# Moving a residual add from VectorE to GpSimd and a norm's statistics behind a row's rounding

**Profile.** The page is one execution under the profiler, slowest core; times in us unless marked ns, Lnnn a source line. Parts: engine busy times, 40 slices in busy tenths (PEclk is TensorE's granted clock), DMA queues, the critical chain, the costliest instruction groups (busy, mean ns, idle before and its releaser), DMA issues.

```text
span 2266.9 us, 51035 instructions
## 1 busy us (share of the span) xinstructions
PE 2145.0 (95%) x14272; PEld 1400.7 (62%) x14272; DVE 2077.6 (92%) x3238; ACT 1338.2 (59%) x2800; POOL 1246.6 (55%) x1805
## 2 busy tenths in 40 slices
PE   4546999999999999999999999999999999999997
PEld 2334666666666666666666666666666666666654
DVE  7878999999999999999999999999999999999885
ACT  5866656665666566656665666566656665666311
POOL 5525566555655655565556655565656556555431
PEclk8667999999999999999999999999999999999999
DMA  7310222232222222321222222222222222222222
GB/s 230 115 52 24 59 50 52 77 69 51 52 77 64 55 51 61 83 55 48 63 64 69 57 60 64 69 56 61 64 50 69 65 65 48 70 66 59 45 56 47
DMA packets 302456, 146.89 MB, mean 65 GB/s; under 512 B 266928, under 2 KB 266928, under 8 KB 301112
## 3 DMA queue, kind: packets, MB, share of 16 engines
q1 hardware_dynamic: 295200, 143.01, 25.5%
q10 hardware_dynamic: 6944, 0.29, 0.2%
HBM read 63.47 MB, written 16.86 MB: 35 GB/s over the span
## 4 chain that ended last, share of the span: by engine, by line
PE 85%; DVE 6%; issue 3%; ACT 3%; POOL 2%; DMA 1%; DVEq 0%; SPq 0%; POOLq 0%; ACTq 0%
PE bank L1261 58%; PE bank L1376 19%; PE bank L1277 7%; PE bank L281 1%; ACT w_gu L582 1%; POOL h2l L569 1%; ACT before L304 1%; DVE amax L362 1%; DVE tq L370 0%; ACT mixed L304 0%; POOL mixed L872 0%; DVE nq L372 0%; DVE amax L402 0%; DMA tab<-in_L_ffn_w_up_dram 0%; DVE h L1205 0%
## 5 line engine op out<-in xcount | busy, mean ns | idle before, releaser
L1261 PE MATMUL bank<-w_gu,xT 128*128 128x352 f16 x5952 | 900.4, 313 | 13.4 <-DMA xT<-hxl 10.7
L1261 PEld LDWEIGHTS bank<-w_gu,xT 128*128 128x128 f16 x5952 | 582.0, 98 | 330.3 <-DMA xT<-hxl 11.1
L1261 PE MATMUL bank<-mixed,w_pr 128*128 128x256 f16 x4608 | 517.9, 274 | 14.7 <-POOL mixed L872 14.7
L1261 PEld LDWEIGHTS bank<-mixed,w_pr 128*128 128x128 f16 x4608 | 452.8, 98 | 82.8 <-issue 15.4
L1376 PE MATMUL bank<-w_dn,h2T 128*128 128x512 f16 x2112 | 468.6, 380 | 6.1 <-DMA h2T<-h2l 6.0
L1376 PEld LDWEIGHTS bank<-w_dn,h2T 128*128 128x128 f16 x2112 | 206.5, 98 | 244.0 <-DMA h2T<-h2l 9.1
L432 POOL TENSOR_SCALAR st<-st 128x1 f32<-128x1 f32 x128 | 118.1, 923 | 307.0 <-DVE st L428 303.7
L304 ACT ACTIVATE before<-bank,a_before 128x128 f32<-128x128 f32 x768 | 275.7, 482 | 16.4 <-ACT before L297 12.8
L304 ACT ACTIVATE mixed<-bank,a_now 128x128 f32<-128x128 f32 x768 | 278.9, 548 | 0.0
L382 ACT ACTIVATE sq<-h 128x704 bf16<-128x704 f32 x128 | 100.8, 788 | 300.9 <-DVE h L368 300.7
L969 ACT ACTIVATE sg<-bank 128x352 f32<-128x352 f32 x256 | 118.3, 463 | 267.8 <-PE bank L1261 266.8
(11 more groups left out here) (117 smaller groups left out, 3128.3 us busy)
## 6 DMA issues: line engine op xcount, KB each, us to landing
xa<-in_L_attn_x_dram SPq DMA_DIRECT2D x64, 256.0 KB, 2.7
x<-in_L_attn_x_dram SPq DMA_DIRECT2D x64, 256.0 KB, 2.9
out_dram<-x SPq DMA_DIRECT2D x64, 256.0 KB, 2.1
tab<-mod_dram SPq DMA_DIRECT2D x8, 1024.0 KB, 4.4
w_dn<-in_L_wmod_dram SPq DMA_DIRECT2D x4, 1024.0 KB, 7.3
h2T<-h2l SPq DMA_TRANSPOSE x256, 2.8
tab<-in_L_ffn_w_gate_dram SPq DMA_DIRECT2D x11, 256.0 KB, 2.9
tab<-in_L_ffn_w_up_dram SPq DMA_DIRECT2D x11, 256.0 KB, 3.5
```

The costliest lines, as they stand in the source:

```text
L1261: last = nc.tensor.matmul(out, left[k][a], right[k][b], start=(k == 0 and i == 0), stop=(k == n - 1 and i == 2))
```

**Timings so far.**

| | before |
|---|---|
| median of 3 runs | 2270.93 us |
| the profiled execution: its own time, its span | 2268.67 us, 2266.9 us |
| PE, PEld busy | 2145.0 us (95%), 1400.7 us (62%) |
| DVE busy | 2077.6 us (92%) |
| ACT, POOL busy | 1338.2 us (59%), 1246.6 us (55%) |
| chain that ended last | PE 85%, DVE 6%, issue 3%, ACT 3%, POOL 2%, DMA 1% |
| mean granted TensorE clock | 0.974 of full |

**Computes.**

```python
h = _layernorm(x, axis=-1) * (1 + ca) + sa
x = x + ga * _L0_attn_ref(h, ...)            # k, v, r, a scan over time, then Wo and the bias bo
h = _layernorm(x, axis=-1) * (1 + cb) + sb
x = x + gb * _L0_ffn_ref(h, ...)             # fp4_linear gate and up (512 -> 1408), silu, fp4_linear down
```

**Patch.** GpSimd adds the attention output (`attn`, in the buffer `ekv`) to the residual tile `x2`, behind its scale parts of the hidden values' second half; a new semaphore `res_p` tells VectorE. VectorE takes the statistics from `x2` after `finish_row` and no longer ahead of it. In the steps that `ends` names (the last four) the row is rounded elsewhere, as before.

```diff
--- before.py
+++ after.py
@@ -143,7 +143,7 @@
         wkv_v = sem("wkv_v")
         rwh_s, rwl_p = sem("rwh_s"), sem("rwl_p")
         o_t, o_v, o_p, o_s = sem("o_t"), sem("o_v"), sem("o_p"), sem("o_s")
-        bias_p = sem("bias_p")
+        bias_p, res_p = sem("bias_p"), sem("res_p")
         aff_p = sem("aff_p")
         xq_v, xq_s, xq_p = sem("xq_v"), sem("xq_s"), sem("xq_p")
         xt_in = sem("xt_in")
@@ -156,7 +156,7 @@
 
         PER = {ln1_v: 2, ln1_p: 3, ln1_s: 1, ln1_t: 1, hT_s: 25, mix_v: 1, kinh_s: 3, kinl_p: 3,
                kvr_t: 3, exp_s: 2, cin_p: 2, cout_p: 2, wkv_v: 12, rwh_s: 1, rwl_p: 1,
-               o_t: 1, o_v: 4, o_p: 3, o_s: 1, aff_p: 2, bias_p: 1, xq_v: 8, xq_s: 1, xq_p: 3, xt_in: 16,
+               o_t: 1, o_v: 3, res_p: 1, o_p: 3, o_s: 1, aff_p: 2, bias_p: 1, xq_v: 8, xq_s: 1, xq_p: 3, xt_in: 16,
                gu_t: 4, sg_s: 4, h2_v: 4, hq_v: 16, hq_s: 2, hq_p: 6, ht_in[0]: 32, ht_in[1]: 32, dn_t: 1, fin_v: 1, fin_p: 1}
 
         def apart(eng):
@@ -925,6 +925,11 @@
                         pool.wait_ge(hq_v, nth(pool, hq_v, g, 9))
                         scale_parts(pool, NBH, 1, SQ, hq_p, lambda k: count(hq_p, g, 3 + k))
                     if runs(n2):
+
+                        attn = ekv[:, :, :].rearrange("p u n -> p (u n)")
+                        pool.wait_ge(bias_p, nth(pool, bias_p, n2))
+                        pool.wait_ge(o_v, nth(pool, o_v, n2, 1))
+                        nc.gpsimd.tensor_tensor(x2[:, n2[1] % 4, :], attn, x2[:, n2[1] % 4, :], ALU.add).then_inc(res_p, 1)
                         pool.wait_ge(o_v, nth(pool, o_v, n2))
                         if past(later(n2, -1)):
                             pool.wait_ge(o_s, nth(pool, o_s, later(n2, -1)))
@@ -1148,17 +1153,14 @@
                         dve.wait_ge(hq_s, nth(dve, hq_s, g, 2))
                         for k in range(5, 9):
                             q1(k)
+                    if runs(n) and not ends(g):
+                        finish_row()
                     if runs(n2):
-                        dve.wait_ge(o_v, nth(dve, o_v, n2, 1))
-                        dve.wait_ge(bias_p, nth(dve, bias_p, n2))
-                        nc.vector.tensor_tensor(x2[:, n2[1] % 4, :], attn, x2[:, n2[1] % 4, :], ALU.add).then_inc(o_v, 1)
-                        dve.wait_ge(o_v, nth(dve, o_v, n2, 2))
+                        dve.wait_ge(res_p, nth(dve, res_p, n2))
                         if past(later(n2, -1)):
                             dve.wait_ge(o_p, nth(dve, o_p, later(n2, -1)))
                         nc.vector.bn_stats(st2[:, 0:6], x2[:, n2[1] % 4, :]).then_inc(o_v, 1)
-                        aggregate(dve, st2, o_v, count(o_v, n2, 3))
-                    if runs(n) and not ends(g):
-                        finish_row()
+                        aggregate(dve, st2, o_v, count(o_v, n2, 2))
                     if runs(p4):
                         wkv_product(p4)
                         for k in range(2):
```

**After the run.** The edit hardly moved the run time (+0.28%).

The changed kernel takes 2275.92 us (median of 8 runs, 2274.27 to 2278.24 us), the kernel before beside it 2268.97 us (8 runs, 2267.63 to 2271.45 us). The ratio is 1.0028, with a 95% interval from 1.0018 to 1.0037: slower by about 0.3%.

A forecast was written before the change was run, and what follows sets the result against it. TensorE was taken to bound the steady part; 1.5 us gained in the steady steps and 1 us in the fill sum to 2.5 us: 2270.9 - 2.5 = 2268.4 us, range 2263.5 to 2272.5 us.

The forecast's parts named there:

- the pricing of the move: Each of 64 steps: VectorE loses a 128x512 pass of 0.69 us, GpSimd gains one of about 1.26 us.
- That TensorE bounds the steady part and can gain at most 2.0 us there: 800 to 1200 us: TensorE busy 399.00 of 400 us; four waits for VectorE, 2.0 us in all; 1.5 us counted.
- The fill: Kernel start, where TensorE waits once for 10.7 us on the first transposed row: 1 us of gain counted.
- the first row ready some 3 us earlier: Fill: VectorE rounds the row ahead of its wait for GpSimd's bias add, so it is ready some 3 us earlier.
- 1 us of gain: Fill: gain kept, as the third block of gate products needs a VectorE product behind the same work as before.
- the moved add: Fill: VectorE's work ahead of the third gate block's product starts 0.7 us earlier without its residual add.
- the slower one: Fill: GpSimd's add is 0.6 us slower where VectorE waits for it, taken off the 0.7 us.
- The way to the other side that the prediction named: Fill and loop turns: statistics 1.5 us later hold up mixed inputs, 8 times 0.7 us: 2276 us; slower by over 0.2%: 0.07.

**Why the prediction was wrong.**

**The main cause.** In this kernel GpSimd's add and VectorE's passes over two SBUF tiles don't run side by side, and the add was put beside two such passes. GpSimd's add takes 1.96 us for 1.27 us, and VectorE's first pass over the second half of the hidden values 1.38 us for 0.53 us, in every steady step. With the add moved to GpSimd and the order left as it was, the kernel took 2276.43 us beside 2267.51 us; with only the statistics moved behind the row's rounding, and the add left on VectorE, 2270.14 us; with the residual left out and a GpSimd memset, which reads no SBUF, in the add's place 2266.73 us; and an extra GpSimd add on foreign data in the kernel before cost 33 us. That the add beside these passes costs the time is shown. That a port is what is shared is the reading of the Trainium skill, "SBUF — State Buffer", section "Who interferes with whom": a VectorE instruction with two SBUF inputs contends with a GpSimd instruction that reads SBUF, not with one that only writes it. The section calls this an exclusive lock, and says that the order of issue decides who is blocked. The traces agree on each point: two inputs in SBUF (the passes over sq and tq, and over nq and shi), the add stretched, the memset not (0.49 us), and the first to be issued unhurt (0.89 us).

**The step that failed** is the pricing of the move: one pass of 0.69 us off VectorE, one of about 1.26 us on GpSimd, and all other passes at their old durations and places. Each price was right where an engine runs alone. Beside each other, VectorE gave away 0.69 us and got 0.85 us back on another pass. And that pass stands elsewhere: the add given away stood behind the transposing transfer of the hidden values, the stretched pass stands ahead of it, so the transfer to h2T, which TensorE's down products read, finds its data complete some 0.85 us later behind the same pass in every step (2.83 us for 1.99 us).

**That TensorE bounds the steady part and can gain at most 2.0 us there** held. With VectorE some 0.6 us a step shorter (the kernel with the memset) the time stayed at 0.9997 of before, 0.9988 to 1.0007. What the prediction lacked was the other side: it priced no loss for hidden values that come later. TensorE now waits ten times for h2T, 4.5 us, all within two steps of a turn of the loop, where VectorE has just lost 2.5 to 2.8 us. Before the change it made that up by 0.49 us a step (31.84 us from one of its reciprocals to the next, beside TensorE's 32.33 us a step); over the 8 steps of a turn that leaves 8 x 0.49 - 2.8 = 1.1 us, by this estimate 0.14 us of room a step. With 4.1 us of waits at the turns themselves that makes 8.6 us of waits in place of 2.6 us. These 6.0 us, and 2.2 us by which the down products are recorded longer in the same stretch (in the whole run 470.9 us for 468.6 us), are the 8.2 us that 57 steady steps lost (1855.08 us for 1846.85 us).

How the 0.85 us becomes this loss is only in part shown. It isn't VectorE's total: with the GpSimd add alone VectorE's stretch from the stretched passes to the scan is 5.87 us beside 5.85 us before (6.07 us with the full change), and the 57 steps still lost 7.3 us. It isn't a later norm either: there GpSimd's norm factors begin 4.02 us behind the same pass, before the change 4.00 us. The later hidden values are what is left, but of the waits in that kernel only 2.1 us are for h2T; 6.0 us stand at the turns of the loop with no releaser in the profile, and what they wait for stays open.

**The fill.** The prediction had the first row ready some 3 us earlier and, after what stands behind it, 1 us of gain. Its own terms for what stands behind give less than it counted: 0.7 us for the moved add less 0.6 us for the slower one is 0.1 us, and not 1 us. The transfer of the row was issued at 209.52 us in place of 210.89 us, 1.4 us earlier, the product that the third block of gate products needs began at 219.78 us in place of 220.31 us, and TensorE was 0.7 us ahead at step 1. That the forecast of 1 us came near this was luck: neither the 3 us nor the sum behind it held. The timeline of the changed kernel's fill:

```profile
202.83 1.38 DVE L370 SCALAR_TENSOR_TENSOR tq<-sqx,hx 128x512 f32<-128x512 bf16 x1 [2.14 <-ACT sqx L382]
...
204.25 1.53 DVE L372 SCALAR_TENSOR_TENSOR nq<-sqx,tq 128x512 f16<-128x512 bf16 x1
...
206.69 1.40 DVE L377 TENSOR_TENSOR hxl<-nq,shi 128x512 f16<-128x512 f16 x1 [0.91 <-POOL slo L391]
...
207.88 1.33 POOL L932 TENSOR_TENSOR x<-ekv,x 128x512 f32<-128x512 f32 x1
208.01 1.48 DVE L377 TENSOR_TENSOR hxl<-nq,slo 128x512 f16<-128x512 f16 x1
```

VectorE did start to round the row at 202.83 us in place of 208.68 us, 5.9 us earlier. But there it ran beside GpSimd's passes, and four passes that took 0.66, 0.69, 0.42 and 0.42 us took 1.38, 1.53, 1.40 and 1.48 us.

**The way to the other side that the prediction named** was that the later statistics hold up the norm factors and the mixed inputs, in the fill and by 0.7 us at each turn of the loop: 2276 us. The time nearly met that number, in the main by another mechanism. The norm factors did begin later, 6.25 us behind VectorE's pass over sq and tq for 4.00 us (the prediction had 1.5 us). But with the later statistics alone, the add left on VectorE, they began 6.00 us behind it, and the kernel took only 2270.14 us beside 2267.51 us, ratio 1.0013 (1.0003 to 1.0023), 2.0 us in the steady steps. How they cost these 2 us stays open. TensorE's waits there stand at the turns of the loop, 4.1 us in six, which is the place and the size that the prediction named; but the kernel before has 2.6 us in five there, and the profile names no releaser for the new ones.

**The evidence was in the trace of before.** Two rows of it, one steady step:

```profile
1031.13 2.05 DVE L1211 TENSOR_TENSOR mixed<-mixed,before 128x1536 f32<-128x1536 f32 x1
1031.65 1.61 POOL L432 TENSOR_SCALAR st<-st 128x1 f32<-128x1 f32 x1
```

A GpSimd instruction on one element per partition takes 1.61 us and ends 0.08 us after a VectorE pass over two SBUF tiles; in the fill, at 184.87 us, beside a VectorE pass that reads one of its inputs from PSUM, the same instruction takes 0.24 us. In the page of before it shows as a mean of 923 ns for 128x1 elements. Such a row says what an add put at such a place would meet.

**What to carry to other kernels.**

Before moving work between VectorE and GpSimd, lay the moved instruction into the timeline: if it reads SBUF and lands beside a VectorE pass with two SBUF inputs, add the wait to both, and on VectorE to the pass that comes next. Then ask what each changed duration stands ahead of, and not only what the sum on the engine becomes: here 0.85 us was added ahead of a transfer for the bounding engine and 0.69 us saved behind it, and with the add alone moved the kernel lost 8.9 us though that stretch of VectorE's work was no longer than before (5.87 us for 5.85 us). And an engine at 94% beside one at 99% is to be read as nearly full until its slack has been counted step by step, stalls at loop turns with it: here 0.14 us in 32.33 us.

**What the runs showed of the hardware.**

- An instruction that waits for the other engine in this way is recorded as issued and busy: the add as 1.96 us for 1.27 us, the pass as 1.38 us for 0.53 us. Busy time rose by 15.8 us on the engine from which work was taken.
- VectorE stands still for 2.5 to 2.8 us at the first pass of a new turn of the loop, six times between 400 and 2000 us (16.0 us before the change, 15.2 us after), with no releaser in the profile.
- TensorE's granted clock near the end differs between executions: a mean of 0.91 or 1.00 between 2170 and 2190 us, which moves 48 products from 7.33 to 9.01 us. It was 0.91 with the full change and with the order alone, 1.00 with the GpSimd add alone and with the memset, so neither part of the change alone accounts for it. A difference of 1.7 us between two profiled executions can be this alone.
